# Keys' parts stored as rows and turned by the DMA's transpose when a head is loaded

### What does this kernel compute?

```python
q = (x @ Wq + bq).reshape(1, B * N, H, hd)
kv = (cond @ Wkv + bkv).reshape(1, -1, 2, H, hd)
k, v = (kv[:, :, 0], kv[:, :, 1])
...
k = _fq_sym(k, axis=-1)     # s = max|k| / 127 of each key and head; k = round(k / s) * s
...
attn = jnp.einsum('bhqd,bhkd->bhqk', q, k)
attn = jax.nn.softmax(attn.astype(jnp.float32), axis=-1)
attn = _fq_unsigned(attn, axis=-1)
out = jnp.einsum('bhqk,bhkd->bhqd', attn, v)
```

### Which lines change?

In the key stage the parts are written in the order head, part, feature, each head padded to 128 columns with zeros, into four buffers of 128 x 2048 bf16. TensorE's turns of the parts, ScalarE's copies of them out of PSUM and the two staging buffers are gone. Each tile of parts is stored as rows in `k_rows`, and its first 128 columns (head 0) are turned by a DMA transpose into the first head's area. The rounding of the keys is split: ScalarE adds the rounding constant, and VectorE takes it off and multiplies by the step in one `scalar_tensor_tensor`. In attention the next head's keys are loaded by four DMA transposes of 1,024 rows x 128 columns at steps 1, 4, 7 and 10 of a head, and the queries at steps 2, 5 and 8; before, there were twelve plain DMAs of 64 KB and three of queries at steps 5 to 12.

```diff
+def key_part(tile, a):
+
+    return tile[:, :].rearrange("p (h a d) -> p h a d", a=CT, d=D)[:, :, a, :]
...
-        parts = [c.sb(f"parts{i}", [P, 3 * CT, P], BF16) for i in range(2)]
-        small = c.sb("small", [P, 3, H], F32)
+        parts = [c.sb(f"parts{i}", [P, H * P], BF16) for i in range(PART_BUFS)]
+        small = [c.sb(f"small{i}", [P, 3, H], F32) for i in range(2)]
...
-                    if g % 2 and live(g - 4, KT):
-                        cols, slot = ds((g - 5) * P, 2 * P), (g - 4) % 4 // 2
-                        after(sp, parts_kept, 2 * (g - 3))
-                        for a in range(3):
-                            sp.dma_start(k_first[a * D:(a + 1) * D, cols],
-                                         k_stage[slot][0:D, a * CT, :]).then_inc(k_stored[slot], 16)
-                        sp.dma_start(t["k_parts"][:, :, cols].rearrange("n p r -> p n r"),
-                                     k_stage[slot][:, :, :]).then_inc(k_stored[slot], 16)
+                    n = g - 4
+                    if live(n, KT):
+                        b = n % PART_BUFS
+                        sp.wait_ge(rest_low_ready, 2 * n + 2)
+                        sp.dma_start_transpose(k_first[:, n * P:(n + 1) * P].rearrange("p (a q) -> p a q", a=1),
+                                               parts[b][:, 0:P]).then_inc(k_stored[b], 16)
+                        sp.dma_start(t["k_rows"][n * P:(n + 1) * P, :], parts[b][:, :]).then_inc(k_stored[b], 16)
...
-                    if live(g - 3, KT):
-                        r = (g - 3) % 2
-                        after(pe, parts_ready, g - 2)
-                        for half in range(2):
-                            after(pe, parts_kept, 2 * (g - 4) + half + 1 if live(g - 4, KT) else 0)
-                            for n in range(BLOCKS):
-                                last = pe.transpose(ps_t[half][:, n, :], parts[r][:, half * BLOCKS + n, :], kept["identb"][:, :])
-                            last.then_inc(parts_turned, 1)
...
+                    n = g - 2
+                    if live(n, KT):
+                        act.wait_ge(kv_math, NPER * (n + 1))
+                        act.activation(norm[n % 2][:, :], norm[n % 2][:, :], ACT.Identity,
+                                       bias=up_down[:, 0:1]).then_inc(rounded, 1)
+
+                    n = g - 3
+                    if live(n, KT):
+                        act.wait_ge(kq_ready, n + 1)
+                        after(act, k_stored[n % PART_BUFS], 16 * K_STORES * (n // PART_BUFS))
+                        act.copy(key_part(parts[n % PART_BUFS], 0), heads(kq[n % 2][:, :])).then_inc(hi_mid_ready, 1)
+
                     if live(g - 1, KT):
                         round_weights(g - 1)
 
-                        for half in range(2):
-                            after(act, parts_turned, 2 * (g - 4) + half + 1)
-                            act.copy(k_stage[r // 2][:, half * BLOCKS:(half + 1) * BLOCKS, (r % 2) * P:(r % 2 + 1) * P],
-                                     ps_t[half][:, :, :]).then_inc(parts_kept, 1)
...
+                for i in range(PART_BUFS):
+                    dve.memset(parts[i][:, :], 0.0).then_inc(const, 1)
...
-                        dve.tensor_scalar(norm[r][:, :], norm[r][:, :], ROUND, -ROUND, ALU.add, ALU.add).then_inc(kv_math, 1)
-                        dve.wait_ge(kv_math, done + 6)
-                        after(dve, parts_ready, g - 2)
-                        dve.tensor_tensor(heads(kq[r][:, :]), heads(norm[r][:, :]), per_head(small[:, 1, :]), ALU.mult).then_inc(kv_math, 1)
+                    n = g - 2
+                    if live(n, KT):
+                        dve.wait_ge(rounded, n + 1)
+                        after(dve, rest_low_ready, 2 * n - 3)
+                        dve.scalar_tensor_tensor(heads(kq[n % 2][:, :]), heads(norm[n % 2][:, :]), -ROUND, per_head(small[n % 2][:, 1, :]),
+                                                 ALU.add, ALU.mult).then_inc(kq_ready, 1)
...
-        LOAD_UNITS, PER_PART, FIRST_PIECE = 8, 4, 5
-        Q_WITH = (0, 2, 4)
-        KQ_LOADS = 16 * (3 * PER_PART + len(Q_WITH))
+        K_AT, Q_AT = (1, 4, 7, 10), (2, 5, 8)
+        KQ_LOADS = 16 * (len(K_AT) + len(Q_AT))
+        K_PIECE = KEYS // len(K_AT)
...
-                def load_piece(h, i):
+                def load_head(h, at):
 
                     slot = h % 2
-                    k, first = h // (P // D), h % (P // D) * D
-                    for n in range(3 * PER_PART * i // LOAD_UNITS, 3 * PER_PART * (i + 1) // LOAD_UNITS):
-                        a, cols = n // PER_PART, slice(n % PER_PART * KEYS // PER_PART, (n % PER_PART + 1) * KEYS // PER_PART)
-                        sp.dma_start(k_head[slot][a * D:(a + 1) * D, cols],
-                                     t["k_parts"][a * CT + k, first:first + D, cols]).then_inc(kq_loaded[slot], 16)
-                    if i in Q_WITH:
-                        part = Q_WITH.index(i)
+                    if at == K_AT[0]:
+                        after(sp, scores_ready, (h - 1) * QT * NCH)
+                    if at in K_AT:
+                        rows = slice(K_AT.index(at) * K_PIECE, (K_AT.index(at) + 1) * K_PIECE)
+                        sp.dma_start_transpose(key_area(head_areas[slot])[:, rows].rearrange("p (a q) -> p a q", a=1),
+                                               t["k_rows"][rows, h * P:(h + 1) * P]).then_inc(kq_loaded[slot], 16)
+                    if at in Q_AT:
+                        part = Q_AT.index(at)
                         sp.dma_start(q_head[slot][part * D:(part + 1) * D, :], t["q_ints"][h, :, :]).then_inc(kq_loaded[slot], 16)
...
-                    h, i = g // QT + 1, g % QT - FIRST_PIECE
-                    if 0 <= i < LOAD_UNITS and h < H:
-                        if i == 0:
-                            after(sp, pv_ready, (h - 1) * QT)
-                        load_piece(h, i)
+                    if g // QT + 1 < H:
+                        load_head(g // QT + 1, g % QT)
...
-        "k_parts": nc.dram_tensor("k_parts", (3 * CT, P, KEYS), BF16, kind="Internal").ap(),
+        "k_rows": nc.dram_tensor("k_rows", (KEYS, H * P), BF16, kind="Internal").ap(),
```

More of the change, by code:

```diff
@@ L373, with key_area @@
 HEAD_AREA = (KEYS + ROWS) // 2
+def key_area(area):
+    return area[:, 0:KEYS // 2].bitcast(BF16)
 def head_views(area):
-    return (area[:, 0:KEYS // 2].bitcast(BF16)[0:3 * D, :], area[:, KEYS // 2:HEAD_AREA].bitcast(BF16)[0:3 * D, :])
+    return (key_area(area)[0:3 * D, :], area[:, KEYS // 2:HEAD_AREA].bitcast(BF16)[0:3 * D, :])
 IN_BUFS = 4
@@ L415, in project_keys_values @@
         c = Core(nc, stack, "kv")
-        BLOCKS = 3 * CT // 2
+        PART_BUFS = 4
         inT = [c.sb(f"inT{i}", [P, CT, BLOCK], F32) for i in range(2)]
@@ L428, in project_keys_values @@
         b1_parts = c.sb("b1_parts", [P, 3, IT], BF16)
-        k_stage = [c.sb(f"k_stage{i}", [P, 3 * CT, 2 * P], BF16) for i in range(2)]
         TERN_BUFS = 4
@@ L438, in project_keys_values @@
         ps_v = c.ps("ps_v", [P, BLOCK], F32)
-        ps_t = [c.ps(f"ps_t{i}", [P, BLOCKS, P], BF16) for i in range(2)]
-        k_stored = [c.sem(f"k_stored{i}") for i in range(2)]
+        k_stored = [c.sem(f"k_stored{i}") for i in range(PART_BUFS)]
         ctx_stored = [c.sem(f"ctx_stored{i}") for i in range(2)]
@@ L449, in project_keys_values @@
         kv_math = c.sem("kv_math")
[L450 to L455, removed]
+        hi_mid_ready = c.sem("hi_mid_ready")
+        rest_low_ready = c.sem("rest_low_ready")
+        rounded = c.sem("rounded")
+        kq_ready = c.sem("kq_ready")
         w_upped = c.sem("w_upped")
@@ L468, in project_keys_values @@
         gated_ready = c.sem("gated_ready")
-        NPER = 7
-        K_STORES = 4
+        NPER = 5
+        K_STORES = 2
         PER_BLOCK = BLOCK // P
@@ L532, in _ @@
                     step(g)
+                for i in range(PART_BUFS):
+                    sp.wait_ge(k_stored[i], 16 * K_STORES * KT // PART_BUFS)
                 for i in range(2):
-                    sp.wait_ge(k_stored[i], 16 * K_STORES * KT // 4)
                     sp.wait_ge(ctx_stored[i], 16 * KEY_BLOCKS // 2)
@@ L587, in _ @@
             def _(act):
-                act.wait_ge(const, 2)
+                act.wait_ge(const, 2 + PART_BUFS)
                 act.wait_ge(gates_in, 64)
@@ L622, in step @@
                         act.copy(inT[n % 2][:, :, at:at + P], ps_in[g % 2][:, :, :]).then_inc(ctx_kept, 1)
+                    n = g - 2
[8 more added lines that the diff above has]
+                        act.copy(key_part(parts[n % PART_BUFS], 0), heads(kq[n % 2][:, :])).then_inc(hi_mid_ready, 1)
                     if live(g - 1, KT):
                         round_weights(g - 1)
[L627 to L630, removed]
-                        for half in range(2):
-                            after(act, parts_turned, 2 * (g - 4) + half + 1)
```

(37 more changed lines are left out.)

### Where does the old version spend its time?

How to read it: one execution, slowest core, us unless ns; L and a number is a source line. 1 busy time by engine, 2 the same in 40 slices (tenths; PEclk the granted TensorE clock), 3 DMA queues, 4 the chain that set the end, 5 groups by cost and what they waited for, 6 DMA issues and landing times.

```text
span 1839.7 us, 35655 instructions
## 1 busy us (share of the span) xinstructions
PE 1574.4 (86%) x13591; PEld 775.1 (42%) x13591; DVE 1662.0 (90%) x2237; ACT 1418.3 (77%) x1383; POOL 1319.4 (72%) x1293
## 2 busy tenths in 40 slices
PE   7799996888988888888888888888888887789985
PEld 4344442444444444444444444444444444333331
DVE  7778886999999999999999999999899998489894
ACT  4467776787889878788887878987888787677771
POOL 0155553898888989897898988898888898355431
PEclk9899996999999999999999999999999999899997
DMA  6758875989867899985789988578787877232313
GB/s 216 239 168 271 276 255 149 173 165 184 152 120 133 151 182 168 169 158 109 144 155 176 171 167 160 98 147 151 142 145 141 150 137 140 58 69 58 86 37 78
DMA packets 688333, 278.23 MB, mean 151 GB/s; under 512 B 611033, under 2 KB 641817, under 8 KB 686882
## 3 DMA queue, kind: packets, MB, share of 16 engines
q1 hardware_dynamic: 686786, 273.01, 70.5%
q0 software_dynamic: 704, 1.62, 0.2%
q10 hardware_dynamic: 672, 1.31, 0.2%
HBM read 88.39 MB, written 35.69 MB: 67 GB/s over the span
## 4 chain that ended last, share of the span: by engine, by line
DVE 43%; PE 15%; POOL 11%; issue 8%; DMA 3%; ACT 2%; SPq 1%; POOLq 0%; DVEq 0%; ACTq 0%
DVE att_scaled L1612 39%; POOL att_probsT L1375 9%; PE att_scores L1172 3%; PE att_ps_o L1188 3%; PE att_scores L1132 2%; PE att_scores L1112 2%; DMA att_pairsT<-att_pairs 2%; ACT att_pairs L1248 1%; POOL att_low_row L1365 1%; PE att_scores L1173 1%; SPq L1016 1%; POOL att_bias_row L1368 1%; DVE att_v_largest L1581 1%; DMA first_head_area<-k_parts 1%; PE att_scores L1074 1%
## 5 line engine op out<-in xcount | busy, mean ns | idle before, releaser
L1612 DVE TENSOR_SCALAR_CACHE_REDUCE att_scaled<-att_scores,layer_nsq 128x1536 f32<-128x1536 f32 (+1 forms) x768 | 1201.5, 1633 | 34.5 <-PE att_scores L1132 33.0
L1375 POOL CAST att_probsT<-att_pairsT 128x2048 bf16<-128x2048 uint8 x512 | 953.6, 1891 | 115.6 <-DMA att_pairsT<-att_pairs 104.2
L1248 ACT ACTIVATE att_pairs<-att_scaled,att_bias_row 128x4096 uint8<-128x4096 f32 x256 | 950.5, 3713 | 83.1 <-DMA att_pairsT<-att_pairs 59.6
L1132 PE MATMUL att_scores<-first_head_area 96*128 96x512 bf16 x1024 | 301.4, 399 | 95.8 <-DVE att_scaled L1612 75.3
L1132 PE MATMUL att_scores<-att_head_area 96*128 96x512 bf16 x1024 | 289.7, 385 | 74.0 <-DVE att_scaled L1612 62.7
L1093 PEld LDWEIGHTS att_ps_o<-att_v_head,att_probsT 128*128 128x128 bf16 x8192 | 243.4, 96 | 64.2 <-issue 5.0
L1093 PE MATMUL att_ps_o<-att_v_head,att_probsT 128*128 128x32 bf16 x8192 | 245.3, 176 | 0.6 <-DMA att_v_head<-layer_w2T 0.6
L1132 PEld LDWEIGHTS att_scores<-first_head_area 96*128 96x128 bf16 x1024 | 82.1, 99 | 259.7 <-DVE att_scaled L1612 171.8
L1132 PEld LDWEIGHTS att_scores<-att_head_area 96*128 96x128 bf16 x1024 | 80.0, 98 | 223.5 <-DVE att_scaled L1612 152.4
L1074 PE MATMUL att_scores<-att_head_area 96*128 96x512 bf16 x621 | 169.6, 382 | 0.0
L1074 PE MATMUL att_scores<-first_head_area 96*128 96x512 bf16 x570 | 158.1, 387 | 0.0
(11 more groups left out here) (172 smaller groups left out, 1737.7 us busy)
## 6 DMA issues: line engine op xcount, KB each, us to landing
layer_w2T<-ctx_T SPq DMA_DIRECT2D x96, 256.0 KB, 3.9
k_parts<-kv_k_stage SPq DMA_DIRECT2D x16, 768.0 KB, 5.1
q_w_in<-in_L_ffn_w_dram SPq DMA_DIRECT2D x32, 256.0 KB, 2.9
kv_weights_ctx_in<-in_ctx_dram SPq DMA_DIRECT2D x32, 256.0 KB, 5.1
kv_weights_w_in<-in_L_ffn_w_dram SPq DMA_DIRECT2D x32, 256.0 KB, 5.1
ctx_T<-kv_inT SPq DMA_DIRECT2D x8, 1024.0 KB, 6.5
att_head_area<-k_parts SPq DMA_DIRECT2D x96, 64.0 KB, 2.9
first_head_area<-k_parts SPq DMA_DIRECT2D x84, 64.0 KB, 3.0
```

What stands on the lines that cost most here:

```text
L1132: last = pe.matmul(buffer[:, x:x + 512], q_head[slot][:, at:at + P], k_head[slot][:, STARTS[j] + x:STARTS[j] + x + 512], start=True, stop= ...
L1248: act.activation(pairs[g % R_BUFS][:, :].bitcast(U8).rearrange("p (c two) -> p two c", two=2), scaled[u][:, :].rearrange("p (two c) -> p t ...
L1375: pool.tensor_copy(probsT[g % C_BUFS][:, parity * HALF:(parity + 1) * HALF, :].rearrange("p k q -> p (k q)"), bytes_now.rearrange("p (n tw ...
L1612: dve.tensor_scalar(scaled[u][:, STARTS[j]:STARTS[j] + WIDTHS[j]], scores[(g * NCH + j) % 2][:, 0:WIDTHS[j]], kept["nsq"][:, g:g + 1], Non ...
```

### How long did it take before?

| | before |
|---|---|
| time, median (lowest to highest) | 1841.24 us (1840.76 to 1843.42) |
| profiled execution: its time, its span | 1841.5 us, 1839.7 us |
| granted TensorE clock, mean | 0.956 |
| PE busy | 1574.4 us (86%) |
| DVE busy | 1662.0 us (90%) |
| ACT busy | 1418.3 us (77%) |
| POOL busy | 1319.4 us (72%) |
| DMA moved | 278.23 MB, mean 151 GB/s |

### Faster or slower?

Run time went down by 2.4%.

| | before | after |
|---|---|---|
| time, median (lowest to highest) | 1842.33 us (1840.76 to 1849.49) | 1798.96 us (1797.28 to 1802.99) |
| profiled execution: its time, its span | 1841.5 us, 1839.7 us | 1802.99 us, 1801.2 us |
| first to last key multiplication | 92.5 to 278.4, 185.9 us | 94.7 to 249.4, 154.7 us |
| last key multiplication to first scores | 20.1 us | 18.6 us |
| first to last scores | 298.5 to 1551.5, 1253.0 us | 268.0 to 1512.9, 1244.9 us |

Both medians are over four executions. The ratio is 0.9763 (95% interval 0.9736 to 0.9789): 43.7 us less, with an interval of 38.9 to 48.6 us. The two profiled spans differ by 38.5 us, since the profiled execution after is the slowest of its four.

A forecast was written before the change was run, and what follows sets the result against it. The prediction took TensorE to set the pace in the key stage and VectorE in attention. It summed 1841 - 18 (key stage) - 15 (earlier keys) + 8 (transposes) = 1816 us, range 1788 to 1848 us.

The forecast's parts named there:

- its first term, the key stage: Key stage: TensorE sets the pace; without turns and their waits, and with DMAs possibly keeping part, 18 us less.
- 20 to 30 us of TensorE's turns: Key stage: turns hold 31.9 us of TensorE with 11.2 us of waits before them; 20 to 30 us counted.
- The DMAs may hold the stage: Key stage: stores grow from 384 to 512 KB a tile, about 330 GB/s; part of the gain can stay there.
- Neither ScalarE nor VectorE takes over: Key stage: ScalarE loses 47.4 us of copies, gains one rounding; VectorE falls near 4.5 us a tile; neither takes over.
- 15 us from earlier keys: Attention: a head's last key pieces, 18 us of the chain, end two units earlier; about 15 us goes.
- 8 us for the transposes: Attention: four key transposes a head share the queue with transposes of probabilities; 8 us taken back.
- The way to end slower: 60 key transposes delay those of probabilities 1 us each, DMAs hold the key stage: about 1860 us; slower, chance 0.13.

### Why was the prediction right, and where its sum was short?

The prediction was 1816 us with a range of 1788 to 1848; 1798.96 us was measured, 43.7 us less than before where 25 were forecast. Direction and range held. Of the 18.7 us that the forecast was short, 13 are in its first term, the key stage. Another 5 are the gap between the two profiled executions, 38.5 us apart, and the medians.

The key stage is measured here from the first to the last key multiplication, in one profile of each kernel. The changed kernel's key stage took 154.7 us in its own profile and 149.7 us in a run that altered only attention, so a difference of stages can be off by about 5 us.

- **The main cause of the measured outcome** is that the change takes a job from both engines that were nearly full in the key stage: twelve turns a tile from TensorE and two copies of 0.79 us a tile from ScalarE. Over the last 20 tiles a tile goes from 5.90 to 4.97 us, and the stage from 185.9 to 154.7 us. In the kernel before, TensorE's own work needed 5.41 us a tile and ScalarE's order held it at 5.90. With only the order on ScalarE changed in the kernel before, so that the rounding of the weights fills ScalarE's one wait, a tile took 5.41 us and the stage 173.2 us. With the turns alone put back into the changed kernel, a tile again took 5.41 us and the stage 168.0 us. So of the 0.93 us that a tile lost, 0.49 us is what ScalarE added and 0.44 us is the turns (0.61 us against the 4.80 us a tile of the run that altered only attention).
- **The key stage, forecast at 18 us, gave 31.2 us (mis-sized).** The prediction read TensorE as the pacemaker, because it was busy 28.96 of 30 us. It was nearly full, but it did not set the pace. ScalarE did: in the kernel before it worked 4.6 us of each 5.9 us tile and stood the other 1.3 us in one wait for GpSimd, in its fixed order. The sum had no term for ScalarE's hold. Filling its wait alone took 12.7 us off the stage (185.9 to 173.2), and the kernel ran at 0.9938 (0.9913 to 0.9962) of the time before.
- **"20 to 30 us of TensorE's turns" (too high: 13.3 us).** The turns' own price is 0.67 us a tile when nothing makes them wait, about 21 us for 32 tiles. They cost 13.3 us in the stage, since the changed kernel's TensorE has slack of 0.24 us a tile (4.97 against 4.73) that the turns use up. The 0.95 us seen before held a 0.29 us wait for ScalarE between the two halves. That the forecast for the stage was not further off is luck: a term too high for the turns stood in for part of ScalarE's missing one.
- **"The DMAs may hold the stage" (right, and its size about right).** Forecast were 330 GB/s; 339 to 354 GB/s were measured, at a share of 1.00 (before: 0.81 at 260 GB/s). The forecast took 2 to 12 us off for them. TensorE's matmuls waited 3.8 us for context tiles and its weight loads 10.0 us. If every tile took the 4.73 us of a tile without waits, 31 tiles would take 146.6 us; measured are 154.7 us, so about 8 us are left to waits of all kinds. The Trainium skill, "DMA: Bandwidth & Descriptors", section "Where 436 GB/s comes from", puts the limit of transfers between HBM and SBUF, on the HBM side, at about 358 GB/s for one core. The rates here count all bytes that the DMAs moved, between SBUF areas too, and with the same key stage but plain loads in attention a window of 30 us moved 383 GB/s, so no run here shows that limit.
- **"Neither ScalarE nor VectorE takes over" (true after the change, for VectorE only because of the moved rounding; ScalarE had the pace already before it).** With the rounding left whole on VectorE in the changed kernel, VectorE was busy 28.64 of 30 us, ScalarE waited 57.1 us for its product, the key stage took 165.8 us and the kernel 1814.97 us (0.9828 of before). The moved half is worth 11 us of the stage there. What it would give in the kernel before was not run.
- **Attention: 15 us from earlier keys, less 8 us for the transposes, 7 in all (the net is right, its two parts are not shown).** 8.1 us were measured between the two profiles. Two profiles of the old attention code took 1253.0 and 1253.5 us from first to last scores and four of the new one 1238.7 to 1249.9 us, so a single difference can be 3 to 15 us. With only the loads moved two steps earlier in the kernel before, and let go earlier to allow that, attention lost 10.1 us (1253.0 to 1242.9), VectorE's idle time went from 34.5 to 22.0 us and the kernel lost 14.6 us (interval 10.2 to 19.0): the timing of the loads is the cause. What the 60 transposes cost could not be separated, so no run shows the 8 us. With plain loads in their place attention took 1238.2 us, just below the 1238.7 to 1249.9 us of the runs that kept them.

The way to end slower, transposes of keys that hold up those of the probabilities, did not come about: these land after 4.6 us (4.5 before). Its price of 1860 us does not follow from its own terms either: 60 transposes at 1 us each are already 60 us.

### What carries over to other kernels?

Add an engine's fixed waits in its own order to its busy time before naming the pacemaker: 78% busy and one wait of 1.28 us a tile is a full engine, and filling that wait with work that is ready took a move of two lines. Where two engines are nearly full, the slower of the two hides the work of the other: relieving ScalarE alone could bring the tile from 5.90 to TensorE's 5.41 us and no further, and only the turns' leaving brought it to 4.97. Before such a change is made, the next engine in line has to be looked at too: here VectorE, which would have held a tile at 5.4 us without the moved rounding. A load for the next phase that waits in a queue behind the current phase's work should be timed by when the queue gets to it, not by its place in the program.

### What did the runs show of the hardware?

VectorE's time for one instruction depends on what GpSimd does at that moment. In the kernel before, one `tensor_scalar` of 128 x 512 f32 took 0.43 us when it began while GpSimd stood still and 1.26 us when it began while a GpSimd subtraction ran. VectorE's timeline:

```profile
206.47 0.43 DVE L718 TENSOR_SCALAR kv_norm<-kv_norm 128x512 f32<-128x512 f32 x1
...
211.28 1.26 DVE L718 TENSOR_SCALAR kv_norm<-kv_norm 128x512 f32<-128x512 f32 x1
```

and GpSimd's:

```profile
204.73 1.16 POOL L679 TENSOR_TENSOR kv_rest<-kv_kq,kv_parts 128x512 f32<-128x512 f32 x1 [2.56 <-ACT kv_parts L640]
206.61 1.29 POOL L681 TENSOR_TENSOR kv_parts<-kv_rest,kv_parts 128x512 bf16<-128x512 f32 x1 [0.73 <-ACT kv_parts L642]
207.87 1.71 POOL L674 TENSOR_TENSOR kv_xb<-kv_xb,layer_bp 128x512 f32<-128x512 f32 x1
211.04 1.22 POOL L679 TENSOR_TENSOR kv_rest<-kv_kq,kv_parts 128x512 f32<-128x512 f32 x1 [1.47 <-ACT kv_parts L640]
```

The first `tensor_scalar` starts in the gap that ends at 206.61 us, the second 0.24 us after a GpSimd instruction has begun, and ends 0.28 us after that one. It is so in the whole stage: all 21 that began while GpSimd stood still took 0.43 us, and 10 of the 11 that began beside a GpSimd instruction took 1.26 to 1.28 us. The same holds for the new `scalar_tensor_tensor` of the changed kernel: 0.68 us when it began alone and 1.65 us beside GpSimd, 1.47 us on average.

It can go the other way. With turns and copies put back into the changed kernel, this instruction mostly began alone or within 0.02 us of a GpSimd one; it then took 0.68 us, and the GpSimd instruction that began with it took 1.72 us, against 1.16 us for the same line where VectorE did not begin with it. In the kernel before, VectorE's additions that read one of their two inputs from PSUM took 0.67 to 0.69 us in either case. The Trainium skill, "GPSIMD Engine Reference", section "Specifications", says that GpSimd's SBUF interfaces are shared with VectorE, and that they contend when VectorE has two SBUF inputs or works in a two-port mode. The `scalar_tensor_tensor` and the additions agree; the `tensor_scalar` has one SBUF input, and no run here shows the mode that it worked in. So an estimate of VectorE's time per tile from mean durations moves when the schedule moves.
